# Linear attention with a post-norm: a second buffer for the normalized input, GpSimd for the base and the residual, ScalarE for the query bias and the squared keys

### What does this kernel compute?

```python
    def _L1_attn_ref(x, Wq, bq, Wk, bk, Wv, bv, Wo, bo, gamma, beta):
        ...
        q = _split_heads(x @ Wq + bq)          # 16 heads of 8 channels
        k = _split_heads(x @ Wk + bk)
        v = _split_heads(x @ Wv + bv)
        q = jax.nn.elu(q) + 1.0
        k = jax.nn.elu(k) + 1.0
        k = k / jnp.sqrt(jnp.sum(k * k, axis=-1, keepdims=True) + EPS)
        scores = jnp.einsum('bhqd,bhkd->bhqk', q, k)
        attn = jnp.einsum('bhqk,bhkd->bhqd', scores, v)
        attn = attn.transpose(0, 2, 1, 3).reshape(b, s, d)
        out = attn @ Wo + bo
        y = x + out
        mu = jnp.mean(y, axis=-1, keepdims=True)
        var = jnp.mean(jnp.square(y - mu), axis=-1, keepdims=True)
        return (y - mu) / jnp.sqrt(var + EPS) * gamma + beta
...
    x = x + _L1_attn_ref(_layernorm(x, axis=-1), L1_attn_Wq, L1_attn_bq, ...)
```

### Which lines change?

`stage` and `y` get two buffers each. GpSimd gets a program of its own: it makes the base of the post-norm, the staged (normalized) input plus bo, right after staging; it adds beta to x, multiplies the normalized y by gamma, and adds the product to x. The second normalization on VectorE goes. VectorE adds the query bias and clamps at 0 in one instruction, straight from PSUM; ScalarE takes the exponential straight from the same bank, with the bias as its bias operand, and squares the keys. The order of VectorE's instructions in a turn is changed, and its chains are replaced by a semaphore for each result. Left out of the diff below are the lists of the semaphores' names.

```diff
--- before.py
+++ after.py
@@ -677,39 +677,43 @@
                                 (blocks[:], dram["L1_blocks"]), (bq[:], dram["L1_bq"]), (bkv[:], dram["L1_bkv"]),
                                 (bo[:], dram["L1_bo"]), (gamma[:], dram["L1_gamma"]), (beta[:], dram["L1_beta"])])
         stats_block(core, "a1s", x, LN_EPS)
-        stage = sb("a1_stage", [P, TPS, D])
+        stage = sb("a1_stage", [P, 2, TPS, D])
         xT = sb("a1_xT", [D, LEN])
-        q_raw, q_exp, q_lin = (sb("a1_" + n, [D, LEN]) for n in ("q_raw", "q_exp", "q_lin"))
+        q_exp, q_lin = sb("a1_q_exp", [D, LEN]), sb("a1_q_lin", [D, LEN])
         q, kv, k = sb("a1_q", [D, 2, LEN]), sb("a1_kv", [P, 2, TPS, 2 * D]), sb("a1_k", [P, 2, TPS, D])
         k_exp, k_lin, k_sq = (sb("a1_" + n, [P, TPS, D]) for n in ("k_exp", "k_lin", "k_sq"))
         k_sum, k_norm, k_inv = (sb("a1_" + n, [P, TPS * HEADS]) for n in ("k_sum", "k_norm", "k_inv"))
         vk, m = sb("a1_vk", [D, D]), sb("a1_m", [D, D])
-        y = sb("a1_y", [P, TPS, D])
+        y = sb("a1_y", [P, 2, TPS, D])
         raw, mv, std, inv = sb("a1_raw", [P, TPS, 6]), sb("a1_mv", [P, TPS, 2]), sb("a1_std", [P, TPS]), sb("a1_inv", [P, TPS])
         eps_col = sb("a1_eps_col", [P, 1])
...
         with nc.Block() as block:
             @block.vector
             def _(dve):
                 nc.vector.memset(eps_col[:], EPS).then_inc(eps_set, 1)
 
                 def turn(b, half, before, now, following, again):
-                    then = Chain(dve, k_chain, b * K_STEPS)
+                    last = 1 - half
                     if following:
-                        if now:
-                            dve.wait_ge(turned, b + 1)
-                        put_normalized(core, dve, b + 1, stage, staged)
+                        if before:
+                            dve.wait_ge(turned, b)
+                            dve.wait_ge(based, b)
+                        for t in range(TPS):
+                            i = TPS * b + TPS + t
+                            nc.vector.tensor_scalar(stage[:, last, t, :], flat(x[:, tile(i), :]), core.mean[:, tile(i)],
+                                                    core.rstd[:, tile(i)], ALU.subtract, ALU.mult).then_inc(staged, 1)
                     if now:
                         dve.wait_ge(q_made, b + 1)
-                        nc.vector.tensor_scalar(q_raw[:], bank[1][:, 0:LEN], bq[:, 0:1], None, ALU.add).then_inc(q_biased, 1)
+                        nc.vector.tensor_scalar(q_lin[:], bank[1][:, 0:LEN], bq[:, 0:1], 0.0, ALU.add, ALU.max).then_inc(q_cut, 1)
                         dve.wait_ge(kv_made, b + 1)
                         nc.vector.tensor_tensor(kv[:, half], bank[2].rearrange("p (t c) -> p t c", t=TPS),
                                                 bkv[:, None, :].to_broadcast([P, TPS, 2 * D]), ALU.add).then_inc(kv_ready, 1)
@@ -717,64 +721,89 @@
                         dve.wait_ge(vk_made, b)
                         nc.vector.tensor_tensor(vk[:], bank[3][:, 0:D], blocks[:], ALU.mult).then_inc(vk_ready, 1)
                     if now:
-                        dve.wait_ge(q_biased, b + 1)
-                        then(nc.vector.tensor_scalar(q_lin[:], q_raw[:], 0.0, None, ALU.max))
+                        dve.wait_ge(kv_ready, b + 1)
+                        nc.vector.tensor_scalar(k_lin[:], kv[:, half, :, 0:D], 0.0, None, ALU.max).then_inc(k_cut, 1)
+                        dve.wait_ge(k_cut, b + 1)
+                        dve.wait_ge(k_exp_ready, b + 1)
+                        nc.vector.scalar_tensor_tensor(k_lin[:], k_exp[:], 1.0, k_lin[:], ALU.min, ALU.add).then_inc(k_bent, 1)
                         dve.wait_ge(q_exp_ready, b + 1)
+                        dve.wait_ge(q_cut, b + 1)
                         nc.vector.scalar_tensor_tensor(q[:, half], q_exp[:], 1.0, q_lin[:], ALU.min, ALU.add).then_inc(q_ready, 1)
-                        dve.wait_ge(kv_ready, b + 1)
-                        then(nc.vector.tensor_scalar(k_lin[:], kv[:, half, :, 0:D], 0.0, None, ALU.max))
-                        dve.wait_ge(k_exp_ready, b + 1)
-                        then(nc.vector.scalar_tensor_tensor(k_lin[:], k_exp[:], 1.0, k_lin[:], ALU.min, ALU.add))
-                        then(nc.vector.tensor_tensor(k_sq[:], k_lin[:], k_lin[:], ALU.mult))
+                        dve.wait_ge(k_squared, b + 1)
                         nc.vector.tensor_reduce(k_sum[:], k_sq[:].rearrange("p t (h f) -> p (t h) f", f=HD), AX.X, ALU.add)\
                             .then_inc(k_summed, 1)
                     if before:
-                        then_y = Chain(dve, y_chain, (b - 1) * Y_STEPS)
-                        for t in range(TPS):
-                            i = TPS * b - TPS + t
-                            ins = nc.vector.tensor_scalar(y[:, t, :], flat(x[:, tile(i), :]), core.mean[:, tile(i)],
-                                                          core.rstd[:, tile(i)], ALU.subtract, ALU.mult)
-                        then_y(ins)
-                        then_y(nc.vector.tensor_tensor(y[:], y[:], bo[:, None, :].to_broadcast([P, TPS, D]), ALU.add))
                         dve.wait_ge(y_made, b)
-                        then_y(nc.vector.tensor_tensor(y[:], y[:], bank[5][:, 0:LEN].rearrange("p (t d) -> p t d", t=TPS), ALU.add))
-                        nc.vector.bn_stats(raw[:, 0, :], y[:, 0, :])
-                        then_y(nc.vector.bn_stats(raw[:, 1, :], y[:, 1, :]))
-                        xs = x[:, tile(TPS * b - TPS, TPS), :]
-                        nc.vector.tensor_tensor(xs, xs, beta[:, None, :].to_broadcast([P, TPS, D]), ALU.add)
-                        nc.vector.bn_aggr(mv[:, 0, :], raw[:, 0, :])
-                        nc.vector.bn_aggr(mv[:, 1, :], raw[:, 1, :]).then_inc(y_varied, 1)
+                        dve.wait_ge(based, b)
+                        nc.vector.tensor_tensor(y[:, last], y[:, last], bank[5][:, 0:LEN].rearrange("p (t d) -> p t d", t=TPS), ALU.add)\
+                            .then_inc(y_added, 1)
+                        dve.wait_ge(y_added, b)
+                        for t in range(TPS):
+                            measure = nc.vector.bn_stats(raw[:, t, :], y[:, last, t, :])
+                        measure.then_inc(y_measured, 1)
                     if now:
+                        if before:
+                            dve.wait_ge(y_measured, b)
                         dve.wait_ge(k_rooted, b + 1)
-                        then(nc.vector.reciprocal(k_inv[:], k_norm[:]))
+                        nc.vector.reciprocal(k_inv[:], k_norm[:]).then_inc(k_inverted, 1)
+                    if before:
+                        if not now:
+                            dve.wait_ge(y_measured, b)
+                        for t in range(TPS):
+                            gather = nc.vector.bn_aggr(mv[:, t, :], raw[:, t, :])
+                        gather.then_inc(y_varied, 1)
+                    if now:
+                        dve.wait_ge(k_inverted, b + 1)
                         nc.vector.tensor_tensor(k[:, half].rearrange("p t (h f) -> p (t h) f", f=HD),
                                                 k_lin[:].rearrange("p t (h f) -> p (t h) f", f=HD),
                                                 k_inv[:, :, None].to_broadcast([P, TPS * HEADS, HD]), ALU.mult).then_inc(k_ready, 1)
-                        assert then.n == K_STEPS, then.n
                     if before:
+                        dve.wait_ge(y_varied, b)
                         dve.wait_ge(y_rooted, b)
-                        then_y(nc.vector.reciprocal(inv[:], std[:]))
-                        for t in range(TPS):
-                            ins = nc.vector.tensor_scalar(y[:, t, :], y[:, t, :], mv[:, t, 0:1], inv[:, t:t + 1],
+                        nc.vector.reciprocal(inv[:], std[:]).then_inc(y_inverted, 1)
+                        dve.wait_ge(y_inverted, b)
+                        for t in range(TPS):
+                            fit = nc.vector.tensor_scalar(y[:, last, t, :], y[:, last, t, :], mv[:, t, 0:1], inv[:, t:t + 1],
                                                           ALU.subtract, ALU.mult)
-                        then_y(ins)
-                        then_y(nc.vector.tensor_tensor(y[:], y[:], gamma[:, None, :].to_broadcast([P, TPS, D]), ALU.mult))
-                        then_y(nc.vector.tensor_tensor(xs, xs, y[:], ALU.add))
-                        assert then_y.n == Y_STEPS, then_y.n
+                        fit.then_inc(y_fitted, 1)
 
                 over_turns(dve, turn)
+            @block.gpsimd
+            def _(pool):
+                def turn(b, half, before, now, following, again):
+                    last = 1 - half
+                    if before:
+                        xs = x[:, tile(TPS * b - TPS, TPS), :]
+                        pool.wait_ge(staged, TPS * b)
+                        pool.sem_inc(core.passed, 1)
```

(52 more changed lines are left out.)

### What did one profiled run look like?

One profiled execution on the slowest core, in us unless ns is written; L12 is line 12 of the kernel. 1 busy time (PEld: TensorE's weight loads), 2 busy tenths in 40 slices (PEclk: granted clock), 3 DMA queues, 4 the chain that ended last, 5 costly groups with the idle time before them and its releaser, 6 DMA issues. The chain is left out here.

```text
span 6307.4 us, 216388 instructions
## 1 busy us (share of the span) xinstructions
PE 5601.7 (89%) x81523; PEld 4594.8 (73%) x81544; DVE 4404.4 (70%) x10828; ACT 3370.6 (53%) x9441; POOL 2577.0 (41%) x2581
## 2 busy tenths in 40 slices
PE   5855589969998999899989999999999859898988
PEld 2243456648886888788778877887788758898988
DVE  6648477768886888688868877887788753333333
ACT  2624246646664666466656655665566524444444
POOL 0000034437772777377637754775577400000000
PEclk9975789989998999999999999999999979898989
DMA  0000000012221222122212221222122100000000
GB/s 14 1 8 3 13 1 1 1 34 65 65 66 41 65 65 65 43 65 65 59 49 66 65 69 38 66 65 62 46 65 66 55 18 0 15 0 15 0 15 13
DMA packets 258352, 241.54 MB, mean 38 GB/s; under 512 B 57536, under 2 KB 251728, under 8 KB 254688
## 3 DMA queue, kind: packets, MB, share of 16 engines
q1 hardware_dynamic: 257632, 230.77, 13.7%
HBM read 39.73 MB, written 2.10 MB: 7 GB/s over the span
## 5 line engine op out<-in xcount | busy, mean ns | idle before, releaser
L1686 POOL TENSOR_TENSOR w_rope<-w_by_cos,w_by_sin 128x512 f32<-128x512 f32 x768 | 976.2, 1271 | 78.2 <-DVE w_by_sin L1618 78.1
L1680 POOL TENSOR_TENSOR w_unit<-w_rope,w_inv_norm 128x512 f32<-128x512 f32 x768 | 800.7, 1043 | 277.6 <-issue 228.6
L1514 PE MATMUL banks<-w_w,w_xT 128*128 128x256 f32 x3072 | 801.5, 384 | 11.9 <-DVE w_by_sin L1618 11.7
L1732 ACT COPY w_v<-banks 128x256 f32<-128x256 f32 x768 | 285.8, 372 | 975.4 <-PE banks L1593 975.4
L1617 DVE TENSOR_TENSOR w_by_cos<-banks,w_cos 128x512 f32<-128x512 f32 x768 | 530.8, 691 | 273.1 <-ACT w_square L1703 267.0
L1670 POOL TENSOR_TENSOR w_prob_n<-w_prob,w_inv_total 128x256 f32<-128x256 f32 x768 | 480.1, 625 | 532.2 <-DVE w_inv_total L1653 523.9
L2208 ACT ACTIVATE m_hid<-banks,m_bias 128x256 f32<-128x256 f32 x1024 | 429.1, 470 | 383.3 <-PE banks L2175 376.8
L1514 PEld LDWEIGHTS banks<-w_w,w_xT 128*128 128x128 f32 x3072 | 529.8, 192 | 58.5 <-DVE w_by_sin L1618 17.4
L2238 DVE SCALAR_TENSOR_TENSOR x<-banks,m_comb,x 128x128 f32 (+1 forms) x512 | 156.0, 346 | 589.3 <-PE banks L2185 589.3
L1593 PE MATMUL banks<-w_w,w_xT 128*128 128x128 f32 x3072 | 550.5, 302 | 7.8 <-ACT w_xT L1694 5.0
L1583 PEld LDWEIGHTS banks<-w_probT,w_v_win 64*64 64x64 f32 x24576 | 429.0, 134 | 128.5 <-issue 127.9
(11 more groups left out here) (432 smaller groups left out, 11500.2 us busy)
## 6 DMA issues: line engine op xcount, KB each, us to landing
w_v_win<-w_v SPq DMA_DIRECT2D x2688, 64.0 KB, 2.0
w_v_win<-w_v SPq DMA_DIRECT2D x384, 32.0 KB, 1.9
w_w<-in_r_w SPq DMA_DIRECT2D x7, 1536.0 KB, 7.6
m_w<-in_m_w SPq DMA_DIRECT2D x8, 1024.0 KB, 5.9
w_wo<-in_r_wo SPq DMA_DIRECT2D x7, 1024.0 KB, 8.0
g_w<-in_g_w SPq DMA_DIRECT2D x6, 384.0 KB, 3.1
out_x<-x SPq DMA_DIRECT2D x1, 2048.0 KB, 8.7
g_w<-in_g_w SPq DMA_DIRECT2D x6, 192.0 KB, 2.9
```

The lines of the kernel that those rows point to most:

```text
L1514: mm = pe.matmul(bank[a][:, t * 2 * P:(t + 1) * 2 * P], xT[:, slot, t * P:(t + 1) * P], w[:, hp, 0:2 * P], start=True, stop=True)
L1680: nc.gpsimd.tensor_tensor(unit[:, a].rearrange("p (g f) -> p g f", f=HD2), rope[:, a].rearrange("p (g f) -> p g f", f=HD2), inv_norm[:, a, ...
L1686: nc.gpsimd.tensor_tensor(rope[:, a], by_cos[:, a], by_sin[:, a], ALU.add).then_inc(roped, 1)
```

### How fast was the old version?

| what | before |
|---|---|
| median of 3 runs | 6306.48 us |
| the profiled execution, its own time | 6309.2 us |
| its span | 6307.4 us |
| the attention of level 1, without its loads and statistics | about 459 to 625 us |
| busy from 490 to 520 us: TensorE, VectorE, ScalarE, GpSimd | 17.55, 25.39, 12.98, 0 us of 30 |
| query bias (VectorE): first and last start | 462.6, 609.5 us (16 turns) |
| ScalarE's table loads in a turn | 2, of 1.28 us |

### Did it help?

Change in run time: -0.5%.

The changed kernel takes 6274.92 us (median of 5 runs, 6273.76 to 6278.87) against 6306.48 us before (median of 5 runs, 6304.77 to 6309.34): 31.6 us less, a ratio of 0.995 with a 95% interval from 0.9936 to 0.9965. The profiled execution took 6274.59 us, with a span of 6272.8 us (before 6307.4).

What follows compares the result with a forecast made beforehand. VectorE set the old pace; a loop through TensorE would bound the new turn at 8.0 us. 15 x (9.8 - 8.0) = 27 us less, about 2 us given back, made 6281 us, 8 times in 10 between 6270 and 6291.

Steps and rivals of the forecast that it cites:

- VectorE's queue bounds the sublayer, and GpSimd has room for four operations: Level-1 attention: VectorE, busy 25.39 of 30 us, sets the pace; GpSimd's four operations take 2.9 us a turn, inside 8.0.
- Two buffers keep GpSimd off the path: Level-1 attention turns: two buffers each for stage and y keep GpSimd's 2.9 us a turn off the path.
- The new turn is 8.0 us, closed by a loop through TensorE: Level-1 attention: VectorE alone would need 6.9 us, but a loop through TensorE closes first, at 8.0 us a turn.
- the branch of the program's loop: In each attention turn: about 0.35 us for the loop's branch, counted in the 8.0 us turn.
- the first three terms: Attention turn: 4.95 us normalization to output matmuls' end, 0.05 handoff, 2.65 from the output's addition to the normalized result.
- GpSimd and VectorE beside each other cost nothing in the likely case: Attention turns: the 8.0 us turn has no term for GpSimd and VectorE slowing each other at the shared memory.
- its case of a slower kernel: Attention turns: shared-memory contention (1.6 us) plus a third table load (1.28 us), 10.9 us a turn, 6325 us; slower 0.02.
- The 3.1 us taken off VectorE count alike: VectorE's attention turn: normalization and bo 1.09, beta 0.35, gamma and last sum 0.9, squares 0.46, clamp 0.33 go: 3.1 us.
- the keys' way over ScalarE: Attention turn: square, table load of 1.28 us and root run beside the output matmuls and end about when they do.
- The third table load: Slower case, attention turn: squaring on ScalarE brings a third table load on the path, 1.28 us.
- The sum: Whole kernel: 15 x (9.8 - 8.0) = 27 us less, about 2 us given back, making 6281 us.
- The 2 us allowed for the end: End of the attention: last turn's end on GpSimd and ten more semaphores to clear give back about 2 us.

### Why the forecast held, and which of its steps did not

**The main cause.** VectorE set the pace of the turns in linear attention, and the change takes work out of its queue. The changed stretch of the program fell from 167.7 to 132.9 us, 34.9 us less, and VectorE's busy time in it from 137.8 to 104.9 us, 33.0 us less; the rest of the span kept its 6139.7 us (6139.9 after). Parts were put back one at a time: with GpSimd's four operations (beta, gamma, residual, base) moved to VectorE the stretch grew by 24.7 us; with the second normalization back by 7.1 us; with the squares and the separate clamp back by 0.8 us. These are no shares of the 34.9 us: a single buffer for the normalized input alone made the stretch 39.7 us longer. And of the 24.7 us only 11.0 are added busy time of VectorE; the rest is waits, as the four operations stood between one turn's result and the next turn's input. The old order of VectorE's instructions, its chained waits and the single buffer of the result were not put back, so what they are worth stays open.

**VectorE's queue bounds the sublayer, and GpSimd has room for four operations.** This step held. GpSimd's operations took 0.72 to 0.77 us each where 726 ns was forecast from another stage, and in the steady turns GpSimd waited 4.2 to 4.8 us for VectorE's normalized result.

**Two buffers keep GpSimd off the path.** This held, and more depends on it than the one clause of the forecast tells. With a single buffer for the normalized input, VectorE waited 2.9 us in each turn for GpSimd to read it, a turn took 10.16 us against 9.80 us in the kernel before, and the program 6312.39 us, 1.0006 of the kernel before (0.9996 to 1.0015): all of the gain gone.

**The new turn is 8.0 us, closed by a loop through TensorE.** The loop is there, but this step missed in size: the mean turn measured 7.51 us. The forecast took 4.95 us from the normalization to the end of the output matmuls, 0.05 us of handoff, 2.65 us from there to the normalized result and 0.35 us for the branch of the program's loop, all from a trace at a granted clock of 0.50, the lower of the two levels (1.2 GHz) throughout. Turns come in two kinds, a longer and a shorter one, mostly in alternation. With GpSimd's operations cut to 2 of 128 channels, a turn of the longer kind at that level measured 4.95, 0.04, 2.67 and 0.19 us, 7.85 in all; the last term came in every second turn only. So the first three terms were right, and the branch was taken too large. With GpSimd's operations whole, the first term grew to 5.36 us and the long turns at the lower level took 8.20 us. Then the clock: the mean granted clock rose to 0.66, and where TensorE ran the transposes and first products at the upper level (2.4 GHz), VectorE no longer waited 0.65 us for the product of values and keys, and the turns took 7.26 to 7.73 us. In three of the five turns of 7.3 us VectorE still waited 0.36 us for the output matmuls; in the other two its own queue and ScalarE's root closed the turn.

That the clock is a helper and not the cause is shown by the old kernel with idle-time products added: its clock rose to 0.79 and its stretch fell by 3.7 us only, and even its turns at the upper level throughout lost only about 0.65 us each. Adding such products to the changed kernel (clock 0.86) brought 1.0 us more, within what chance can do. Why the clock rose by itself is not settled. TensorE idled less for its next normalized input, 1.6 instead of 3.3 us a turn, but in the kernel with a single buffer it waited 3.9 us (the steady turns took 10.66 us, and TensorE was busy 45.2 of 80 us, against 47.6 in the kernel before), and the clock was 0.57 there and not 0.50.

**GpSimd and VectorE beside each other cost nothing in the likely case.** This step missed. The forecast had their contention only in its case of a slower kernel, at an assumed 1.6 us a turn. With GpSimd's operations cut to 2 of 128 channels the turn fell from 7.51 to 6.78 us and the stretch by 12.8 us. In that are 1.9 us behind the last turn by which GpSimd's own last operations are shorter, and a clock of 0.81 instead of 0.66; at equal clock the price of the contention was 0.35 us in a long turn at the lower level (8.20 against 7.85 us) and 0.9 to 1.1 us at the upper. In the changed kernel's trace the clamp of the keys takes 553 ns on average and 283 ns with GpSimd's work cut, the sum of two SBUF tensors 667 against 426 ns, the normalization 529 against 342 ns. The instruction that adds the bias out of PSUM keeps its 0.67 us beside GpSimd. And one case shows the manner: GpSimd's addition ran from 508.91 to 509.68 us, VectorE's sum was issued at 509.13 and ended at 509.96, as if its usual 0.43 us had begun at 509.53, just before GpSimd's end. The Trainium skill, page "SBUF — State Buffer", section "SBUF: two separate sides", says that GpSimd and VectorE contend for one shared port pair, held for a whole instruction, when VectorE's instruction reads two SBUF tensors (and GpSimd's reads SBUF) or runs in a two-port mode. The traces agree, with the numbers above: held up were the sum with two SBUF inputs, and the clamp and the normalization, which read one tensor in SBUF and write to it (256 elements in 283 ns alone, against 426 ns for the sum), but not the addition that reads PSUM. That the clamp and the normalization run in such a mode is shown by no row; only the clamp's speed speaks for it.

**The 3.1 us taken off VectorE count alike.** This step missed for one part. The 0.79 us of squares and clamp are worth 0.8 us in the whole stretch and not in a turn: with both back on VectorE the turn was 7.53 us. The forecast let the keys' way over ScalarE end with the output matmuls. That held in the turns of 8.2 us. In the turns in which TensorE was early by its clock, it ends later. ScalarE squares the keys, only then loads the root's table for 1.28 us (510.43 to 511.71), then takes the root, and VectorE waits 0.43 us for it. Before the change nothing stood between the copy of the matrix and the table load (copy to 512.09, load from 512.11), which ran while VectorE squared. The third table load that the forecast named in its case of a slower kernel did not come: there are two in a turn, as before. The Trainium skill, page "ScalarE: Activation LUTs", section "What ACT_TABLE_LOAD costs", gives about 1283 ns for a load and another 1380 ns of drain with each switch; the trace agrees on the load. The square ended at 510.42, 0.01 us before the load, and the root started at 511.73, 0.02 us behind it, so that no drain shows here, ahead of the load or behind it: the switch cost 1.3 us.

**The sum.** The forecast of 6281 us came from 15 turns times 1.8 us less 2 us. A turn gave 2.29 us (34.4 us in 15). Most of that slip lies in the sum itself: it set the mean of all 15 old turns, 9.8 us, which has the short first and last ones in it, against a steady new turn of 8.0 us. In the 11 turns without the first two and the last two the old kernel took 10.18 us a turn and the changed one 7.68 us. Against 10.18 the forecast's own 8.0 us would have given 2.18 us a turn. The 2 us allowed for the end did not come: from the last turn's query instruction to the next sublayer's load it took 17.2 us (575.26 to 592.41) against 17.6 us (609.54 to 627.18). In that the ten more semaphores show with 0.3 us (2.99 against 2.73 us from the last sum's end to the load); that VectorE's shorter queue makes up for them and for GpSimd's end was not shown apart. The stretch gave 34.9 us, and the medians differ by 31.6 us.

That the total came within 6.1 us of the forecast is in part luck. The contention and the clock, both left out, nearly cancel: an estimate from the turns at the lower level is 7.7 us without the contention (7.85 and 7.53 us for the two kinds), 8.1 us with it (8.20 and 7.98 us), and the clock brought that back to 7.68 us.

### What carries over to other kernels?

Work moved off the engine that sets the pace pays in full only as far as nothing else closes the turn; look for each moved piece at what will wait for its result (here the squares' move held back a table load that had run for free). Before handing elementwise work to GpSimd, look at what VectorE will run beside it: by these traces its PSUM-reading instructions can stand there unharmed, and those with two SBUF inputs, or a clamp or scaling from SBUF to SBUF, can not. A buffer that a second engine starts to read may need its double: here the faster engine waited 2.9 us a turn without it. And in a forecast, set a steady turn against a steady turn, not against a mean with the short first and last turns in it.

### What was not expected of the hardware?

GpSimd's 128x256 float32 operations on SBUF, 0.72 us each, stretch VectorE's SBUF-only operations beside them by 0.19 to 0.27 us on average and by 0.40 us in one case; with GpSimd's work cut to 2 of 128 channels a turn took 6.78 instead of 7.51 us, part of it by a higher clock. The granted clock of TensorE rose in this stretch from 0.50 to 0.66 with the same products in shorter turns; shorter turns are not the whole reason, as it was 0.57 also with a single buffer, where the turns were longer than in the kernel before.
